# Batches of a hybrid attention kernel without a loop on TensorE, with other units for row maxima and statistics

**Profile.** How to read it: one execution, slowest core, us unless ns; L and a number is a source line. 1 busy time by engine, 2 the same in 40 slices (tenths; PEclk the granted TensorE clock), 3 DMA queues, 4 the chain that set the end, 5 groups by cost and what they waited for, 6 DMA issues and landing times. The chain is left out here.

```text
span 3217.9 us, 44570 instructions
## 1 busy us (share of the span) xinstructions
PE 2966.5 (92%) x15220; PEld 1931.0 (60%) x15220; DVE 1841.3 (57%) x3276; ACT 1583.4 (49%) x2876; POOL 477.0 (15%) x334
## 2 busy tenths in 40 slices
PE   4889998999998998998999898679999999999998
PEld 3435455555455554554654544558888888888887
DVE  4555555555555565555565453226666666666665
ACT  1444554554554554454455454415555555555554
POOL 3121222222221221221221201410000000000000
PEclk9899999999999999999999998859999999999999
DMA  3112112113113013112111112210000010000100
GB/s 102 34 27 60 21 40 87 21 39 88 21 26 102 21 21 93 34 21 65 54 29 42 51 40 66 79 54 14 29 19 33 7 39 33 7 33 7 39 20 13
DMA packets 40219, 130.91 MB, mean 41 GB/s; under 512 B 6728, under 2 KB 16080, under 8 KB 34768
## 3 DMA queue, kind: packets, MB, share of 16 engines
q1 hardware_dynamic: 35808, 112.59, 13.0%
q0 software_dynamic: 4208, 15.73, 1.9%
HBM read 43.89 MB, written 33.55 MB: 24 GB/s over the span
## 5 line engine op out<-in xcount | busy, mean ns | idle before, releaser
L1309 DVE TENSOR_REDUCE row_max<-bank 128x1 f32<-128x512 f32 x1024 | 658.6, 685 | 479.1 <-PE bank L835 477.6
L1128 ACT ACTIVATE prob<-bank 128x512 f32<-128x512 f32 x1024 | 556.4, 597 | 427.5 <-PE bank L886 425.3
L865 PE MATMUL bank<-prob,v 128*32 128x512 f32 x2048 | 552.0, 618 | 11.2 <-DVE gmean L1283 9.0
L865 PE MATMUL bank<-prob,ones 128*32 128x512 f32 x2048 | 552.0, 618 | 0.0
L835 PE MATMUL bank<-stack 96*128 96x512 f32 x1024 | 406.5, 465 | 90.6 <-DMA stack<-qk_parts 42.1
L835 PEld LDWEIGHTS bank<-stack 96*128 96x128 f32 x1024 | 165.4, 193 | 453.5 <-issue 247.1
L886 PE MATMUL bank<-stack 98*128 98x512 f32 x1024 | 386.6, 455 | 9.4 <-ACT prob L1128 6.2
L1768 ACT ACTIVATE z<-z,norm_shift,norm_scale 128x512 f32<-128x512 f32 x256 | 199.1, 778 | 258.9 <-DVE h_lo L1812 258.9
L1757 ACT ACTIVATE z<-z,norm_shift,norm_scale 128x512 f32<-128x512 f32 x256 | 198.8, 777 | 224.7 <-DVE h_lo L1799 165.6
L1799 DVE TENSOR_TENSOR h_lo<-z,h_hi 128x512 fp32r<-128x512 f32 x256 | 176.5, 689 | 225.7 <-ACT h_hi L1759 225.5
L1808 DVE TENSOR_TENSOR z<-z,gate 128x512 f32<-128x512 f32 x256 | 177.2, 692 | 116.9 <-ACT z L1768 116.9
(11 more groups left out here) (198 smaller groups left out, 4884.5 us busy)
## 6 DMA issues: line engine op xcount, KB each, us to landing
stack<-qk_parts SPq DMA_DIRECT2D x192, 256.0 KB, 4.9
xin<-x SPq DMA_DIRECT2D x8, 1024.0 KB, 4.8
x<-x SPq DMA_DIRECT2D x8, 1024.0 KB, 7.3
tokens_after_attention<-x SPq DMA_DIRECT2D x8, 1024.0 KB, 3.9
tokens_normed<-xn_padded SPq DMA_DIRECT2D x8, 1024.0 KB, 7.0
x_normed<-tokens_normed SPq DMA_DIRECT2D x8, 1024.0 KB, 4.8
tokens<-tokens_after_attention SPq DMA_DIRECT2D x8, 1024.0 KB, 4.8
out<-tokens POOLq DMA_DIRECT2D x16, 512.0 KB, 3.2
```

The lines of the kernel that those rows point to most:

```text
L865: last = pe.matmul(O[half][col:col + HD, :], ones[:, 0:HD] if i else v[:, t, h * HD:(h + 1) * HD], prob[:, u % 4, ab, :], start=t == 0, st ...
L1128: act.activation(prob[:, u % 4, ab, :], T[ab].tile[:, :], ACT.Exp, scale=HEAD_SCALE)\
L1309: dve.tensor_reduce(mx[:, h % 2, t, half:half + 1], M[half].tile[:, :], AXX, ALU.max)\
```

**Starting point.**

- time, median of 3 runs: 3218.79 us (3218.25 to 3221.18)
- profiled execution, its own time: 3219.47 us
- its span: 3217.9 us
- TensorE matmul busy: 2966.5 us (92%)
- VectorE busy: 1841.3 us (57%)
- ScalarE busy: 1583.4 us (49%)
- GpSimd busy: 477.0 us (15%)
- mean granted TensorE clock: 0.963

**Reference program.**

```python
# x: (8, 256, 32, 32); N = 1024 tokens; 8 heads of 32
# layer 0
g = groupnorm(x, 32 groups)
q, k, v = split(qkv_w @ g + qkv_b)
attn = softmax(q k^T / sqrt(32)) v            # full attention per batch and head
v_diff = L_hat @ L_hat @ L_hat @ v            # constant matrix over the tokens
x = x + proj_w @ (alpha * attn + (1 - alpha) * v_diff) + proj_b
# layer 1
t = tokens(x)
t = t + window_attention(layernorm(t))        # 7 neighbours, q/k/v of 256 channels
t = t + moe(layernorm(t))                     # 8 experts, 3 layers each, gates from the mean over batches
```

**Change tried.** TensorE's loop over batches 1 to 6 is written out in full; the other engines keep theirs. In the pairs with index 2 and 3 no row tiles are computed in units 0 and 1, and units 2 and 3 have two each (a pair has 16 tiles as before). The statistics of the next batch's group norm move from unit 15 to unit 12, and with them, since they are given relative to it, the group means (unit 16 to 13), the steps that follow them, and the two norms (units 19 and 20 to 16 and 17).

```diff
-STATS_AT = UNITS - 1
+STATS_AT = UNITS - 4
 MEANS_AT = STATS_AT + 1
 NORMED_AT = {STATS_AT + 4: 0, STATS_AT + 5: 1}
...
 ROW_TILES = ((2, 1, 0, 2, 1, 1, 2, 1, 1, 1, 0, 1, 1, 2, 0, 0),
              (0, 1, 1, 2, 1, 1, 2, 1, 1, 1, 0, 2, 2, 1, 0, 0),
-             (0, 1, 1, 2, 1, 1, 1, 2, 1, 0, 0, 2, 2, 2, 0, 0),
-             (0, 2, 1, 2, 2, 2, 0, 2, 1, 0, 0, 2, 1, 1, 0, 0))
+             (0, 0, 2, 2, 1, 1, 1, 2, 1, 0, 0, 2, 2, 2, 0, 0),
+             (0, 0, 2, 2, 2, 2, 1, 2, 1, 0, 0, 2, 1, 1, 0, 0))
...
-            turn_of_loop(0, False, True)
-            with pe.Fori(1, B - 1) as b:
-                turn_of_loop(b, True, True)
-            turn_of_loop(B - 1, True, False)
+            for b in range(B):
+                turn_of_loop(b, b > 0, b + 1 < B)
             project_mix(B - 1)
```

**Predicted.** TensorE, working almost without a break to about 1,950 us, was taken as the bound, so waits removed shorten the run unless replaced. Rows -17, loop +2, statistics +7 sum to -8 us: 3,211 us, range 3,190 to 3,227.

**After the run.** Change in run time: +0.5%.

The changed kernel takes 3238.47 us (median of 5 runs, 3234.88 to 3241.11) against 3218.79 us before. The ratio on record is 1.005, 95% interval 1.0036 to 1.0065: slower by 0.5%, outside the range of 3,190 to 3,227 us. Ratios here are taken from all runs and are not the quotient of two medians (1.006 here); those of the experiments compare with the kernel before as it was timed again beside them (median 3220.64 us for the first four, 3222.33 us for the last two).

The account below looks back on a forecast made before the run.

Parts of the forecast that it names:

- the statistics at unit 12: Attention part, first pair: statistics and norms moved earlier cost net +1 us per batch, +7 us in all.
- The mechanism: Units 12 and 13: statistics, 3.5 us on VectorE, come between the maxima; a tile waits some 2.3 us.
- the sum: Whole kernel: rows -17, loop +2, statistics +7, together -8 us, giving 3,211 us.
- The credit: Statistics part: TensorE's 1.5 us wait for the group means, 9.0 us in all, goes.
- strongest way to slower: Whole kernel: x no earlier, ScalarE takes back all 32 us, statistics cost 2 us per batch: 3,229 us.
- The loop: TensorE's batch changes: unrolled, 26.8 us of issue waits at five back edges become waits for x; net +2 us.
- The rows: Pairs with index 2 and 3: moving tiles removes 32 us of stack waits, half given back; net -17 us.
- the tiles: Units 2 and 3 now bring two row tiles each, 2.7 us of VectorE; part of the half given back.
- the exponentials: Units 0 and 1 become so short that ScalarE's exponentials and drains show through; part of the half given back.

**Why the prediction was wrong.**

Forecast were 8 us less, measured 19.7 us more (3238.47 us against 3218.79).

**The main cause: the statistics at unit 12.** Moved alone, they made the kernel slower by 0.61% (3242.81 us; interval 0.41 to 0.80%), as much as the whole change (0.5%). The prediction put this part at +7 us, 1 us per batch. The mechanism was right and the wait nearly so: VectorE's chain of 3.3 us (3.5 forecast) comes between the maxima of units 12 and 13, and TensorE waits 1.94 us (2.3 forecast). The term that was mis-sized is what the wait costs. It was counted as its own length, and no term of the sum held the clock. After the wait the granted clock fell from 2.4 to 1.2 GHz and the same two matmuls took 1.39 us where they had taken 0.73; in four of the five batches read the clock averaged 0.83 over 20 us where it had been 1.00, another 3.4 us of full-speed work each time, and in the fifth it did not fall. So the first pair of heads got 4.1 us longer. The credit was mis-sized too: the 1.5 us wait for the group means went, but a wait of 1.0 us for the stack copies came in its place, and the second pair got only 0.9 us shorter, by a clock of 1.00 in all batches where it had been 0.97 in three of five. Net, the part cost some 3.3 us per batch where the sum had 1, and more than the 2 us that its strongest way to slower (3,229 us) allowed. The Trainium skill, TensorE: Matmul & The Clock Gate, in the section on HAM oscillation, describes a kernel whose waits for DMA, some 3 to 5 us each, drop the array to half rate, so that the next burst starts slow. The trace agrees in kind, but with a shorter wait and not every time: 1.94 us of idle time was followed by a mean clock of 0.83 in four batches and of 1.00 in one.

That it is the waits that set this off, and not the statistics' place: with the row tiles of unit 13 taken away but the means' matmul still at 13, the wait became one for the statistics (14.1 us, six times, up to 2.4) and the kernel stayed at 3245.4 us. With the means' matmul at unit 15 as well, both waits were gone, the clock stayed at 1.00, and the kernel took 3210.03 us, 0.28% under the kernel before. How much of the cost is the wait and how much the clock can be read from single batches. With the row tiles of unit 13 taken away and the means' matmul at 13, the clock stayed at 1.00 in two batches, whose first pair took 91.2 and 90.8 us, and fell to 0.83 over the last 20 us in two others with waits as long, which took 93.9 and 93.7: the slower clock costs some 3 us when it comes. With the statistics moved alone that is an estimate of 1.9 us of wait and 2.7 us of clock per batch, worked out from the five batches; the back-edge waits of that execution were by chance 0.7 us per batch shorter, which makes 3.9 us, against 4.1 measured. Why the clock fell in some batches and not in others was not shown.

**The loop: right.** The prediction said that TensorE's 26.8 us of back-edge waits would turn into waits for x, because SyncE issues x as its tenth transfer after the last scores whatever TensorE does. The loop written out alone gave a ratio of 1.0012 (0.9998 to 1.0025), about +4 us where the sum had +2, and 39.9 us of waits for VectorE's residual, seven times, where before there had been 8.2. What shows the cause is the counter-test: with x issued ahead of the six stack copies, 15 us before the first of them in the change of batch that was read, the same written-out loop took 3174.19 us, 1.4% under the kernel before; the change of batch and first pair fell from 88.4 to 78.9 us at a granted clock of 1.00. The Trainium skill, DMA: Bandwidth & Descriptors, in the section on queues, rings and completion order, says that each DMA engine takes up the descriptors of a ring in order. No run here isolates that: at the last change of batch before, x was issued at 1778.22 us, 13.7 us after the copies began at 1764.54, and was there for VectorE, which waited for it, at 1786.28, so that the larger part of the delay passed before x was issued at all.

**The rows: right sign, too large, and for a reason that was half wrong.** The prediction gave 32 us of removed DMA waits and half of it back to ScalarE's exponentials and to two tiles per unit, net -17 us. The rows alone gave 0.28% (interval 0.09 to 0.48%), about 9 us. The pair with index 3 gained 3.0 us per batch, more than its 2.4 us wait, as its clock rose from mostly 0.94 to between 0.97 and 1.00. The pair with index 2 lost 1.9 us, 0.7 of it more waiting and most of the rest a clock that fell from between 0.97 and 1.00 to between 0.94 and 0.97: ScalarE's next q/k eviction waits for the same copies (4.77 us in one place), VectorE's residual stands behind it in order, and TensorE waits for the residual (2.90 us there, up to 4.4 in the changed kernel). Of what the prediction gave back, the tiles were there (waits for row maxima rose from 22.1 to 27.2 us), the exponentials were not (6.2 to 6.4 us), and the largest item, waits for the residual (1.9 to 17.8 us), was missing.

The three parts measured alone multiply to 1.0012 x 0.9972 x 1.0061 = 1.0045, within the interval of the whole change (1.0036 to 1.0065). So no interaction of the parts has to be assumed. The sum of -8 us failed on the term for the statistics, which came to about 20 us (0.61%) and not 7, and on that for the rows, about -9 us (-0.28%) and not -17.

**What to carry to other kernels.**

On an engine that is nearly always busy, price a new wait by its length and by the slower clock behind it (here 1.9 us of wait brought about 2.7 us of clock per batch), and look at the granted clock of the stretch before the sum is made. Before taking a wait away, ask who else waits for the same event: a transfer that gates TensorE may also gate an in-order engine whose later work TensorE needs, and a loop's back edge may hide a transfer that lands no sooner. The statistics moved early were harmless once nothing was placed directly behind them, and the loop written out paid only once x was issued before the stack copies.

**What the runs showed of the hardware.**

- A single idle time of TensorE of 1.94 us, after nearly 40 us at a mean granted clock of 1.00, was followed by matmuls at half rate (1.39 us against 0.73 for the same pair); the idle times of 3.21 and 2.48 us at a loop's back edge were each followed by such a stretch (0.41 us against 0.28 for a matmul of 256 columns). It did not come every time: in two of five batches a wait of 2.4 us left the clock over the last 20 us of the pair at 1.00.
- Each of the five back edges of the TensorE loop cost two issue waits, 5.7 us together in the one read closely; entering and leaving the loop cost none. Written out, all were gone.
- The wait at the back edge also hid what stood behind it: with the loop alone written out the granted clock of the first 35 us behind the last scores did not rise (0.85 to 0.90, before 0.90 to 0.95).
